# Output weights' sums and split parts made in the projection's last group, attention reordered

## What was changed

The output weights are loaded, summed and split in the projection's last group, one part in each of its 56 steps: ScalarE makes the high part, VectorE the low part and the sums (which GpSimd made before), and GpSimd issues the loads of the pieces and the stores of both parts to `split_scratch`. The buffer is `rows`, which has no other use in that group. O0 and O1 then load the parts like every later output stage, and `sum_scratch` is gone. The first score tiles' parts are stored within the last steps of the projection. In the attention the low parts of the probabilities are made one step earlier, the last additions of an output stage are spread over two steps of the next one, the transposes of the gated values come one step later, the load of the bias row comes later, the PSUM banks of the last output stage are exchanged, and the last stores are cut to one for each tile.

```diff
+OUT_PARTS = [("b21", 2), ("b22", 5), ("b11", 0), ("t3", 1), ("t2", 4), ("t4", 3), ("t1", 6)]
+OUT_PIECE = {"b21": "b21", "b22": "b22", "b11": "b11", "t3": "b12", "t2": "b11", "t4": "b21", "t1": "b22"}
+OUT_SUMS = {3: ("b22", "b12"), 4: ("b12", "b11"), 5: ("b21", "b11"), 6: ("b22", "b11")}
...
 # phase_a: n counts the 56 parts, u the 8 units (4 row blocks x 2 column halves), k the 7 parts of one
+    def out_piece(u, name):
+        i = (PIECES.index(name) - u) % len(PIECES)
+        return rows[:, 0, i * W:(i + 1) * W]
+    def out_split(n):
+        return rows[:, 1, n % 2 * 2 * W:(n % 2 + 1) * 2 * W].rearrange("p (h w) -> p h w", h=2).bitcast(F32R)
 # phase_a, sync
+                    if not more and idx == NI - 1 and s > PART:
+                        ahead.keep(sp, s - PART - 1)
 # phase_a, scalar
+        def out_high(n):
+            u, k = n // NPARTS, n % NPARTS
+            if k == 0:
+                act.wait_ge(s_uload, 16 * (u + 1))
+            if k == 1:
+                act.wait_ge(s_uload1, 48 * (u + 1))
+            if k in OUT_SUMS:
+                act.wait_ge(s_usum, out_sums(n))
+            wait(act, s_ust[n % 2], 16 * (n // 2))
+            nc.scalar.activation(out_split(n)[:, 0, :], out_piece(u, OUT_PIECE[OUT_PARTS[k][0]]), ACT.Copy
+                                 ).then_inc(s_uhi, 1)
...
+                    if not more:
+                        out_high(idx * IPI + s)
 # phase_a, vector
+        def out_low(n):
+            dve.wait_ge(s_uhi, n + 1)
+            parts = out_split(n)
+            nc.vector.tensor_tensor(parts[:, 1, :], out_piece(n // NPARTS, OUT_PIECE[OUT_PARTS[n % NPARTS][0]]),
+                                    parts[:, 0, :].bitcast(F32), ALU.subtract).then_inc(s_ulo, 1)
+        def out_sum(n):
...
+            target = out_piece(u, OUT_PIECE[OUT_PARTS[k][0]])
+            op = ALU.add if k == 4 else ALU.subtract
+            nc.vector.tensor_tensor(target, out_piece(u, name), out_piece(u, other), op).then_inc(s_usum, 1)
...
+                    if not more:
+                        n = idx * IPI + s
+                        out_low(n)
+                        if n + 1 < UNITS * NPARTS:
+                            out_sum(n + 1)
 # phase_a, gpsimd
+        def load_piece(u, name):
...
+            pool.dma_start(out_piece(u, name), source).then_inc(s_uload if name == "b21" else s_uload1, 16)
+        def store_part(n):
...
+            pool.wait_ge(s_ulo, n + 1)
+            pool.dma_start(split_scr[tile, :, :, kt % 2 * W:(kt % 2 + 1) * W].rearrange("h p c -> p h c"),
+                           out_split(n).bitcast(F32)).then_inc(s_ust[n % 2], 16)
+        for n in range(UNITS * NPARTS):
+            u, k = n // NPARTS, n % NPARTS
+            store_part(n)
+            if u + 1 < UNITS:
+                if k in (3, 5):
+                    pool.wait_ge(s_usum, out_sums(n + 1))
+                for name in {3: ("b21",), 5: ("b22", "b12"), 6: ("b11",)}.get(k, ()):
+                    load_piece(u + 1, name)
 # phase_b
-        return t in ((0, 1) if kind == "O" else (0, BATCH))
+        return kind != "O" and t in (0, BATCH)
...
+    def bank_set(w, q):
+        return (BANK_A, BANK_B)[(q + (w == NQ - 1)) % 2]
 # phase_b, sync: stores at the end
-        store(NQ - 1, C12)
-        store(NQ - 1, C22)
+        for j in range(QT):
+            sp.wait_ge(b_oev, (NQ - 1) * EVS + EV[6] + 2 * j + 2)
+            for c in (C12, C22):
+                base, col = out_rows(NQ - 1, c)
+                sp.dma_start(out[base + j * P:base + (j + 1) * P, col:col + W], out_tile(NQ - 1, c, j)
+                             ).then_inc(b_st[c], 16)
 # phase_b, scalar, values(t) (vector with low_probability in the same way)
+                if i + 1 < LEN["V"]:
+                    high_probability(t, 2 * i + 2)
+                    high_probability(t, 2 * i + 3)
                 if i <= 2 and t != 1:
                     exponential(t, 10 + 2 * i)
...
-                for k in (2 * i, 2 * i + 1):
-                    if not (t >= 2 and k < 2):
-                        high_probability(t, k)
 # phase_b, tensor, values(t)
-                if t % 2 == 1 and i in (1, 2, 5, 6):
-                    m = {1: 0, 2: 2, 5: 4, 6: 6}[i]
+                if t % 2 == 1 and i in (2, 3, 6, 7):
+                    m = {2: 0, 3: 2, 6: 4, 7: 6}[i]
 # phase_b, gpsimd
-        def sum_weights(kt):
...
-            nc.gpsimd.tensor_tensor(b12, b22, b12, ALU.subtract).then_inc(b_wsum, 1)
-            pool.wait_ge(b_wsum, 4 * kt + 1)
-            nc.gpsimd.tensor_tensor(b11, b12, b11, ALU.add).then_inc(b_wsum, 1)
...
-            for name, of in (("b22", 1), ("b11", 2), ("b12", 3), ("b21", 4)):
-                pool.dma_start(sum_scr[of - 1, kt * P:(kt + 1) * P, :].rearrange("p (a w) -> p a w", a=2),
-                               weight_piece(name)).then_inc(b_wst, 16)
 # phase_b, vector, values(t)
-                if t >= 2 and i == 0:
-                    take_product(t - 2, NP - 1, range(QT))
...
+                if t >= 2 and i < 2:
+                    take_product(t - 2, NP - 1, (2 * i, 2 * i + 1))
```

More of the change, by code:

```diff
@@ L97, in layer_kernel @@
         with ExitStack() as a_memory:
-            first = phase_a(nc, a_memory, whole, psum, common, x, xT, W_blocks, b_cols, WqT, keysT,
-                            k_scr, q_scr, z_scr, v_scr, stat_scr, t_scr, ahead, T, C, D, NE, RD, RANK, KT, TG, NG)
-        second = phase_b(nc, whole, psum, common, first, ahead, x, Wo, bo, B_T, k_scr, q_scr, z_scr, v_scr, split_scr, sum_scr, out,
+            first = phase_a(nc, a_memory, whole, psum, common, x, xT, W_blocks, b_cols, WqT, keysT, Wo, B_T,
+                            k_scr, q_scr, z_scr, v_scr, split_scr, stat_scr, t_scr, ahead, T, C, D, NE, RD, RANK, KT, TG, NG)
+        second = phase_b(nc, whole, psum, common, first, ahead, x, Wo, bo, B_T, k_scr, q_scr, z_scr, v_scr, split_scr, out,
                          T, C, D, S, QG, NQ, KEYT, DT)
@@ L135, with out_home @@
 CHAINED = (1, 4, 6)
+SPLIT_TILES = 32
+def out_home(w, i):
+    return SPLIT_TILES + w * 14 + i
 SUMMED = {2: ("t3",), 3: ("t2", "t4"), 5: ("t1",)}
@@ L270, in phase_a, with out_sums @@
     s_amv = sem("s_amv")
+    s_uload = sem("s_uload")
+    s_uload1 = sem("s_uload1")
+    s_usum = sem("s_usum")
+    s_uhi = sem("s_uhi")
+    s_ulo = sem("s_ulo")
+    s_ust = [sem(f"s_ust{i}") for i in range(2)]
+    NPARTS = len(OUT_PARTS)
+    UNITS = 2 * (D // P)
+    assert UNITS * NPARTS == IPG
+    def out_piece(u, name):
[3 more added lines that the diff above has]
+        return rows[:, 1, n % 2 * 2 * W:(n % 2 + 1) * 2 * W].rearrange("p (h w) -> p h w", h=2).bitcast(F32R)
+    def out_sums(n):
+        return n // NPARTS * len(OUT_SUMS) + min(max(n % NPARTS - 2, 0), len(OUT_SUMS))
     def t_tile(idx, s):
@@ L831, in sum_weights @@
                 nc.vector.tensor_tensor(t_tile(5, s), t_tile(5, s), w_raw[:, s % RAW], ALU.subtract).then_inc(s_tsum, 1)
+        def out_low(n):
[5 more added lines that the diff above has]
+            u, k = n // NPARTS, n % NPARTS
+            if k not in OUT_SUMS:
+                return
+            name, other = OUT_SUMS[k]
+            if k == 3:
+                dve.wait_ge(s_uload1, 48 * (u + 1))
+            else:
+                dve.wait_ge(s_usum, out_sums(n) - 1)
+            if k == 4:
+                dve.wait_ge(s_ulo, u * NPARTS + 3)
+            target = out_piece(u, OUT_PIECE[OUT_PARTS[k][0]])
+            op = ALU.add if k == 4 else ALU.subtract
+            nc.vector.tensor_tensor(target, out_piece(u, name), out_piece(u, other), op).then_inc(s_usum, 1)
         def s3(g, p):
@@ L1214, in gpsimd, with weights_kept @@
             load_b22(s)
+        def load_piece(u, name):
+            kt, col = u % (D // P), (int(name[2]) - 1) * (C // 2) + u // (D // P) * W
+            source = (Wo if name[1] == "1" else B_T)[kt * P:(kt + 1) * P, col:col + W]
+            pool.dma_start(out_piece(u, name), source).then_inc(s_uload if name == "b21" else s_uload1, 16)
+        def store_part(n):
+            u, product = n // NPARTS, OUT_PARTS[n % NPARTS][1]
+            kt, w = u % (D // P), u // (D // P)
+            tile = out_home(w, 2 * product + kt // 2)
+            pool.wait_ge(s_ulo, n + 1)
+            pool.dma_start(split_scr[tile, :, :, kt % 2 * W:(kt % 2 + 1) * W].rearrange("h p c -> p h c"),
+                           out_split(n).bitcast(F32)).then_inc(s_ust[n % 2], 16)
+        pool.wait_ge(s_amv, len(OWN_AT) + NTOK * (NG - 1))
+        for name in ("b21", "b22", "b11", "b12"):
+            load_piece(0, name)
+        for n in range(UNITS * NPARTS):
+            u, k = n // NPARTS, n % NPARTS
+            store_part(n)
[4 more added lines that the diff above has]
+                    load_piece(u + 1, name)
+    def weights_kept(engine):
+        for i in range(2):
+            engine.wait_ge(s_ust[i], 16 * (UNITS * NPARTS // 2))
     def stored(engine):
@@ L1242, in phase_a, with phase_b @@
```

(141 more changed lines are left out.)

44 lines of the change are left out of this document (9 added, 35 removed).

## The program it belongs to

```python
def reference(x, Wqkv, bqkv, Wo, bo, A_w, B_w, Wq_w, keys):   # x: 2 x 2048 x 2048, fp32
    xn = _layernorm(x, axis=-1)
    # attention, one head of 512
    qkv = (jnp.einsum('bsc,cf->bsf', xn, Wqkv) + bqkv).reshape(B, S, 3, 512)
    q, k, v = qkv[:, :, 0], qkv[:, :, 1], qkv[:, :, 2]
    p = jax.nn.softmax(jnp.einsum('bqd,bkd->bqk', q, k) / sqrt(512), axis=-1)
    a = jnp.einsum('bqk,bkd->bqd', p, v)
    # 64 experts of rank 8, 16 of them taken for each token
    scores = jnp.einsum('bsr,er->bse', jnp.einsum('bsd,rd->bsr', xn, Wq_w), keys)
    gate = ...                                   # softmax over the 16 best, 0 elsewhere
    z = jnp.einsum('bsd,nd->bsn', xn, A_w) * repeat(gate, 8)     # 512 wide
    return x + (a @ Wo + bo) + 2 * (z @ B_w.T)
```

## Baseline

| | before |
|---|---|
| median of 3 runs | 2850.82 us (2848.02 to 2853.05) |
| profiled execution, its own time | 2847.05 us |
| its span in the profile | 2845.2 us |
| TensorE (PE) busy | 2691.4 us, 95% |
| VectorE (DVE) busy | 1893.2 us, 67% |
| ScalarE (ACT) busy | 972.6 us, 34% |
| GpSimd (POOL) busy | 508.0 us, 18% |
| moved by DMA | 641.99 MB, 226 GB/s |
| mean granted TensorE clock | 0.979 |

### Profiler output for the unedited kernel

One profiled execution on the slowest core, in us unless ns is written; L12 is line 12 of the kernel. 1 busy time (PEld: TensorE's weight loads), 2 busy tenths in 40 slices (PEclk: granted clock), 3 DMA queues, 4 the chain that ended last, 5 costly groups with the idle time before them and its releaser, 6 DMA issues.

```text
span 2845.2 us, 32373 instructions
## 1 busy us (share of the span) xinstructions
PE 2691.4 (95%) x11728; PEld 2193.4 (77%) x11728; DVE 1893.2 (67%) x2251; ACT 972.6 (34%) x1261; POOL 508.0 (18%) x374
## 2 busy tenths in 40 slices
PE   6998999999999999999878989989999999999998
PEld 4776878878887888888766877877778878787777
DVE  6966875567646776455557496695784857648586
ACT  3552326522472323223234333333332233222311
POOL 1010000000000000000247421323323242233440
PEclk9999999999999999999989999999999999999999
DMA  7698756455654463324877659578677685756775
GB/s 297 208 358 256 246 179 198 132 174 178 200 186 141 141 207 119 104 95 157 330 274 290 236 200 361 200 249 313 256 285 265 219 305 202 279 208 245 283 250 198
DMA packets 258273, 641.99 MB, mean 226 GB/s; under 512 B 26176, under 2 KB 50880, under 8 KB 253888
## 3 DMA queue, kind: packets, MB, share of 16 engines
q1 hardware_dynamic: 212656, 502.48, 51.0%
q0 software_dynamic: 19600, 73.41, 6.9%
q10 hardware_dynamic: 25856, 63.99, 6.5%
HBM read 484.59 MB, written 155.21 MB: 225 GB/s over the span
## 4 chain that ended last, share of the span: by engine, by line
PE 76%; DVE 8%; DMA 6%; issue 4%; ACT 2%; POOL 1%; SPq 1%; ACTq 0%; DVEq 0%; POOLq 0%
PE psum L752 36%; PE psum L1801 12%; PE psum L1803 12%; PE psum L1802 12%; PE psum L687 2%; DVE part_out L2231 1%; DMA split_scratch<-r_lo 1%; DVE prob L2156 1%; POOL part_out L2051 1%; DMA r_lo<-split_scratch 1%; DMA w_raw<-t_scratch 1%; DMA stat_scratch<-mv 1%; DMA part_out<-x 1%; DVE r_lo L2120 1%; ACT w_hi L487 1%
## 5 line engine op out<-in xcount | busy, mean ns | idle before, releaser
L813 DVE TENSOR_TENSOR w_lo<-w_raw,w_hi 128x1024 fp32r<-128x1024 f32 x224 | 274.2, 1224 | 432.3 <-ACT w_hi L487 432.2
L487 ACT ACTIVATE w_hi<-w_raw 128x1024 fp32r<-128x1024 f32 x224 | 237.5, 1060 | 776.9 <-PE psum L752 686.0
L752 PE MATMUL psum<-w_hi,s_hi 128*128 128x512 f32 x896 | 350.8, 391 | 17.3 <-DVE w_lo L813 16.4
L752 PE MATMUL psum<-s_hi,w_hi 128*128 128x512 f32 x896 | 352.8, 394 | 11.7 <-DVE s_lo L818 6.7
L752 PE MATMUL psum<-s_hi,w_lo 128*128 128x512 f32 x896 | 351.3, 392 | 0.0
L752 PE MATMUL psum<-s_lo,w_hi 128*128 128x512 f32 x896 | 351.1, 392 | 0.0
L752 PE MATMUL psum<-w_hi,s_lo 128*128 128x512 f32 x896 | 349.7, 390 | 0.0
L752 PE MATMUL psum<-w_lo,s_hi 128*128 128x512 f32 x896 | 349.6, 390 | 0.0
L1801 PE MATMUL psum<-p_hi,r_hi 128*128 128x512 f32 x512 | 211.4, 413 | 55.6 <-DVE p_lo L2161 30.3
L1996 POOL TENSOR_TENSOR run_sum<-run_sum,prob 128x512 f32<-128x512 f32 x98 | 165.3, 1687 | 315.3 <-ACT prob L1647 307.2
L752 PEld LDWEIGHTS psum<-w_hi,s_hi 128*128 128x128 f32 x896 | 168.7, 188 | 57.2 <-DVE w_lo L813 17.3
(11 more groups left out here) (196 smaller groups left out, 5146.9 us busy)
## 6 DMA issues: line engine op xcount, KB each, us to landing
r_hi<-split_scratch SPq DMA_DIRECT2D x180, 512.0 KB, 3.7
r_lo<-split_scratch SPq DMA_DIRECT2D x180, 512.0 KB, 4.9
w_raw<-t_scratch SPq DMA_DIRECT2D x128, 512.0 KB, 4.0
w_raw<-W_blocks SPq DMA_DIRECT2D x96, 512.0 KB, 3.8
split_scratch<-r_hi SPq DMA_DIRECT2D x60, 512.0 KB, 7.2
split_scratch<-r_lo SPq DMA_DIRECT2D x60, 512.0 KB, 8.0
part_out<-x POOLq DMA_DIRECT2D x28, 1024.0 KB, 14.0
out<-part_out SPq DMA_DIRECT2D x28, 1024.0 KB, 8.8
```

The lines of the kernel that those rows point to most:

```text
L487: nc.scalar.activation(w_hi[:, s % RAW], w_raw[:, s % RAW], ACT.Copy).then_inc(s_whi, 1)
L752: mm = pe.matmul(psum[:, bank, :], stationary, moving, start=(k == 0 and n == 0 and not chained), stop=(k == HK - 1 and n == 2), skip_grou ...
L813: nc.vector.tensor_tensor(w_lo[:, s % RAW], w_raw[:, s % RAW], w_hi[:, s % RAW].bitcast(F32), ALU.subtract).then_inc(s_wlo, 1)
```

## Forecast, written ahead of the run

The prediction took TensorE to bound the kernel, with roughly 127 us to be won. Its terms, 28, 14, 14 and 4 us less 5, gave 55 us won, so 2796 us, with a range of 2768 to 2836.

## On the chip

Change in run time: -3.5%.

The changed kernel takes 2749.36 us (median of 4 runs, 2746.81 to 2754.36), the kernel before in the same session 2849.93 us: a ratio of 0.9648, 95% interval 0.9632 to 0.9665, or 100.6 us less. The profiled execution has a span of 2746.8 us against 2845.2 us.

A forecast was written before the change was run, and what follows sets the result against it.

The forecast's parts named there:

- about 127 us of losses: Attention: TensorE time lost, counted from matmuls at 226 ns each; roughly 127 us that can be won.
- the sum: Whole kernel: 28, 14, 14 and 4 us won, less 5, make 55 us, so 2796 us.
- the 16.21 us store: First 200 us of the attention: the chain stands 16.21 us on a split part's store, with VectorE behind it.
- the 16 MB that go with the sums: First stretch of the attention: 16 MB of scratch traffic of the sums, which the change takes out.
- the tail: Last 66 us: about 11 us lost, 4 us forecast won by finer last stores.
- the first stretch: First 200 us of the attention: about 48 us lost to output weights' traffic and element work, 28 us forecast won.
- 1680 to 1760: Next output stage: about 19 us lost, with chained VectorE operations and a 13.20 us reload wait; 14 us forecast won.
- 1820 to 2040: Attention, 1820 to 2040: about 26 us lost, 14 us forecast won.
- 2040 to 2780: Attention, 2040 to 2780: about 24 us lost, no gain forecast.
- The cost in the last group: Projection's last group: 88 VectorE operations add some 53 us, which fits its idle time, with perhaps 5 us lost.
- The way to the slower side: Last group: 56 steps each waiting 2 us for a store lose 112 us, about 2903 us; chance of slower 0.10.

## Looking back

### Why the gain was larger than forecast

**Main cause.** Moving the output weights into the projection's last group is the larger half. With only that done the kernel took 2792.2 us, 58.3 us less than before. It wins 27.6 us in S0 to V1, where leaving out the sums alone, with all else as before, won 24.3, and 28.0 us in O0 and O1, where a step of VectorE falls from 9.13 to 6.98 us without the weights' low part; with three quarters of each low part left out of the kernel before, these two stages were 12.1 us shorter. With only the order of the attention changed the kernel took 2827.3 us, 23.3 us less. The remaining 19 us come only with both, some 13 of them in V2 and V3: there the order ends the waits for the probabilities' low parts (7.3 us before), but by itself it uncovers waits for reloaded parts (13.4 us), and the weights' move ends those (1.1 us left). The others go with V1, which the order alone makes 10.7 us longer and both together do not.

**What bounds the kernel** was read rightly: a lossless TensorE with 226 ns for a matmul, and about 127 us of losses in the attention to be won. 103.1 us of that were won. Two readings ahead of the sum were loose: directly behind the 16.21 us store stands a high part on ScalarE, and VectorE only after it; and the 16 MB that go with the sums are 16 loads of weight pieces and 16 stores of sums, of 512 KB each, and the loads did not vanish but moved into the projection's last group.

**The step that failed** is the sum's terms for the attention, which left the order of the attention out but for 4 us at the tail for finer last stores. The sum was 28 us in the first stretch (S0 to V1), 14 for 1680 to 1760, 14 for 1820 to 2040, nothing for 2040 to 2780, 4 at the tail, less 5: 55 us. Measured by stage, S0 to V1 won 39.5 us, O0 with V2 19.0, O1 with V3 22.5, O2 to O6 18.4 and O7 3.8; the last projection group lost 5.3. The 28 us for the first stretch are what the weights win there by themselves (27.6), and the 14 us each are what O0 and O1 win by themselves (13.6 and 14.4). What had no term: in the first stretch some 12 us around V0, from the end of S1 into V0; 13.5 us in V2 and V3, inside the two stretches of 14; and the 18.4 us from O2 to O6. Of these, the 12 and nearly all of the 13.5 come only when the order is changed as well, and of the 18.4 some 11 come with the order alone; 5.9 us, in O2, come without it. Before, TensorE waited 30.3 us for the probabilities' low parts, ten times, the largest item of its table of waits in the attention; the forecast named the move of those parts in no term. The tail's 4 us were near, and for the reason given in the larger part: from the last matmul to the end it takes 10.7 us before and 8.1 after.

**The cost in the last group** was judged rightly (5 us forecast, 5.3 measured, 4.2 to 5.9 in three other kernels with the same work there), but the forecast gave no reason for it, so the size is luck. VectorE and ScalarE had room, as argued. What cost time was one weight load that took 13.48 us instead of 9.1, behind the loads of the attention's first tiles and under DMA traffic that rose from a share of 0.42 to 0.71 in this group.

**The way to the slower side**, each of the 56 steps held 2 us by a split part's store, did not come: the group took 5.3 us more, not 112.

**Lost time counts twice.** Of the 103.1 us, 67.8 were idle time of TensorE and 35.3 its busy time, some 25 of that matmuls at the lower clock level. In the kernel before TensorE stood idle for 14.2 us ahead of V0's first matmul; after it the engine ran at 1.2 GHz for a while (granted clock 0.91 over the whole of V0), with matmuls 0.43 us apart instead of 0.23 at 2.4 GHz:

```profile
1479.64 0.77 PE L1801 MATMUL psum<-p_hi,r_hi 128*128 128x512 f32 x1 [14.21 <-issue]
1480.20 0.63 PE L1802 MATMUL psum<-p_lo,r_hi 128*128 128x512 f32 x1
1480.63 0.63 PE L1803 MATMUL psum<-p_hi,r_lo 128*128 128x512 f32 x1
```

The forecast took the losses from counts of matmuls, so this part was in the 127 us.

### What to carry to other kernels

When two changes act on the same stretch, read what waits next beneath the wait that each removes: here the order alone gave 23 us, the weights alone 58, and both 101, since in two stages the order alone only exchanged one wait for another. Give each part of a change a term of its own in the sum, the small reorderings too, and look for its wait in the table of waits; a part without a term is forecast at zero. Work whose inputs are there from the start can be made early, where the bounding engine has no wait and the helpers have room: 56 high parts, 56 low parts and 32 sums cost some 5 us there, and moving them made the kernel 58 us shorter by itself.

### What the runs showed of the hardware

VectorE and GpSimd slow each other. A VectorE subtraction or sum of two SBUF tiles of 128x1024 takes 1.22 us alone and 2.2 to 2.3 us when GpSimd is already adding two SBUF tiles as it starts (medians in the attention of the kernel before). When GpSimd's addition begins only after it, it keeps its 1.22 us (20 cases). One GpSimd addition of 128x512 takes up to 2.3 us where the two meet, and 1.37 us otherwise (2.74 for two). VectorE's additions with one operand in PSUM (0.68 us each) were the same beside GpSimd, in 57 cases of the kernel before. A quarter of the elements (128x256) took 0.42 us alone and 1.5 us beside GpSimd: about 1.1 us is added at either size, so there a smaller instruction is not cheaper in proportion.

The Trainium skill, GPSIMD Engine Reference, section Specifications, says that GpSimd's SBUF interfaces are shared with VectorE, with contention for VectorE instructions that have two SBUF inputs. The trace agrees: 1.22 against 2.2 us with two SBUF inputs, and no difference seen with one of them in PSUM.
